# A fused attention and mixture-of-experts kernel: the second batch's projections move into the first attention, and attention's output is computed untransposed

## The diff under test

Batch 1's layer norm, transposes, keys and values are issued during and after batch 0's attention, in banks that the FFN uses later, with part of the work buffers as scratch; `fill` matmuls there go from 35 to 17. The first `body` has no attention work before its scores, which stay at step 6. Attention's output is computed with the queries on the partitions (`E` is the stationary operand, 36 matmuls of 128 columns instead of 12 of up to 512), so its copy and its transposes go. `Y2_h` and `Y2_l` are doubled, and the copy of their second half goes. The high part of the down weights is made by GpSimd instead of ScalarE, and their centring is cut in two. The high part of the up weights is made before the first exponentials. In the later passes the layer norm, powers and residual of the FFN's end are a step or so earlier.

```diff
-        Y2_h, Y2_l = sb("Y2_h", [P, T], F32R), sb("Y2_l", [P, T], F32R)
+        Y2_h, Y2_l = sb("Y2_h", [P, 2, T], F32R), sb("Y2_l", [P, 2, T], F32R)
...
+        def front_bank(b, h, what):
+            return (UB if what == "keys" else GB)[h] if b == 1 else SC[h]
+
+        def gate_bank(b, h):
+            return [DB, GB[2]][h] if b == 0 else SC[1 - h]
...
+            sp.dma_start(X[:, 1, :, :], xt[1]).then_inc(x_second, 16)
             sp.dma_start(Wd_s[:, 0:NR, :], wd.rearrange("e i h -> (e i) h").rearrange("(c p) h -> p c h", p=P)
                          ).then_inc(wd_loaded, 16)
...
# GpSimd
+            pow_ln1(1, 0)
+            pow_ln1(1, 1)
             pow_attention(0, 0)
-            pool.wait_ge(wd_upper, 1)
-            lower_down(0, NC // 2)
+            key_products(1, 0)
+            key_products(1, 1)
             pow_ln2(0, 0)
             pow_attention(0, 1)
-            lower_down(NC // 2, NC - 1)
-            lower_down(NC - 1, NC, LASTC).then_inc(wd_split, 1)
+            pool.wait_ge(down_centred, 1)
+            split_down(0, DOWN_CUT)
             pow_ln2(0, 1)
-            pow_ln1(1, 0)
-            pow_ln1(1, 1)
-            key_products(1, 0)
-            key_products(1, 1)
+            pool.wait_ge(down_centred, 2)
+            split_down(DOWN_CUT, NC - 1)
+            split_down(NC - 1, NC, LASTC).then_inc(wd_split, 1)
...
# TensorE
-            def attend(b, h, j0, j1):
+            def attend(b, h):
 
                 pe.wait_ge(vp_ready, NH * b + h + 1)
                 if h == 1:
                     pe.wait_ge(ez_ready, b + 1)
-                end = TPH * (h + 1)
-                for j in range(j0, j1):
-                    u = UNITS.index((h, j))
-                    c0 = UNIT_COL[u]
-                    last = nc.tensor.matmul(SC[1 - h][:, c0:HALF], VP[:, u, :],
-                                            E[:, UNIT_AT[u]:UNIT_AT[u] + HALF - c0], start=j == 0, stop=j == end - 1)
-                if j1 == end:
-                    last.then_inc(pv_ps, 1)
-
-            def oT(b, h):
-                pe.wait_ge(o_ev, NH * b + h + 1)
-                transposes(SC[1 - h], lambda t: OT[:, (h * TPH + t) * P:(h * TPH + t + 1) * P]).then_inc(oT_ps, 1)
+                for t in range(TPH):
+                    js = range(TPH * h + t + 1)
+                    for j in js:
+                        u = UNITS.index((h, j))
+                        at = UNIT_AT[u] + t * P - UNIT_COL[u]
+                        last = nc.tensor.matmul(SC[1 - h][:, t * P:(t + 1) * P], E[:, at:at + P], VP[:, u, :],
+                                                start=j == 0, stop=j == js[-1])
+                last.then_inc(pv_ps, 1)
...
+                if s == 2:
+                    pe.wait_ge(wT_ready, 2)
...
-                        if first and k == 0:
-                            weightsT(f, 0, alone=True)
-                            keys(b, 0)
-                            projections(f, 3)
-                        if first and k == 2:
-                            projections(f, 4)
...
+                        down(f, k + 4 - LAG_D, first)
                         sum_all(b)
-                    if k == 8:
-                        attend(b, 1, 0, 2)
-                        oT(b, 0)
-                        attend(b, 1, 2, NT)
-                    if k == 9:
-                        oT(b, 1)
+                    if k == at + 1:
+                        attend(b, 0)
+                    if k == at + 2:
+                        attend(b, 1)
...
             fill(5)
-            attend(0, 0, 0, TPH)
             sum_all(0)
-            attend(0, 1, 0, 2)
-            oT(0, 0)
-            attend(0, 1, 2, NT)
-            oT(0, 1)
-            fill(14)
+            attend(0, 0)
+            attend(0, 1)
+            yT(1, 0)
+            yT(1, 1)
+            fill(6)
             y2T(0, 0)
-            fill(14)
+            keys(1, 0)
+            values(1, 0)
+            keys(1, 1)
+            values(1, 1)
             pe.wait_ge(wgu_split, 2)
             projections(0, 0)
             y2T(0, 1)
+            fill(4)
             gate(0, alone=True)
             projections(0, 1)
-            yT(1, 0)
-            projections(0, 2)
+            weightsT(0, 0, alone=True)
+            weightsT(0, 1, alone=True)
...
# ScalarE
+            act.wait_ge(wu_loaded, 32)
+            nc.scalar.activation(Wu_h[:, :], Wu_s[:, :], ACT.Copy).then_inc(wu_upper, 1)
             for u in range(NU):
                 exps(0, u)
             factor(0)
-            act.wait_ge(wu_loaded, 32)
-            nc.scalar.activation(Wu_h[:, :], Wu_s[:, :], ACT.Copy).then_inc(wu_upper, 1)
-            evacuate(0, 0)
             o_squares(0, 0)
...
# VectorE, body and first attention
+                    if k == 20 and not first and not last:
+                        ffn_out(f - 1, 1)
                     if not (first and k < 2):
                         product(f, k)
...
-                    if k == (8 if last else 20) and not first:
+                    if k == 8 and last:
                         ffn_out(f - 1, 1)
...
             scale_values(0, 1)
+            ln1_variance(1, 0)
+            ln1_variance(1, 1)
             epsilon(0)
-            centre_down()
+            centre_down(0)
             x1(0, 0)
-            ln1_variance(1, 0)
+            centre_down(1)
             x1(0, 1)
-            ln1_variance(1, 1)
+            yT(1, 0)
+            yT(1, 1)
             y2T(0, 0)
...
```

More of the change, by code:

```diff
@@ L46 @@
 NSH = NC - NR
+DOWN_CUT = 6
 def rows(c):
@@ L167, in sandwich, with first_norm, second_norm_columns, key_scratch @@
         Wg_s, Wu_s = work[:, 0:FF], work[:, FF:2 * FF]
+        def first_norm(b):
+            return S[:, :, :].rearrange("p n (t d) -> p (n t) d", d=P) if b == 1 else Y
+        def second_norm_columns(b):
+            return TU[:, :, :].rearrange("p n t -> p (n t)") if b == 0 else YF[:, :]
+        def key_scratch(b):
+            flat = H[:, 2:4, :].rearrange("p n t -> p (n t)") if b == 1 else OT[:, :]
+            return flat.rearrange("p (t d) -> p t d", d=P)
         H_h, H_l = sb("H_h", [P, RING, HALF], F32R), sb("H_l", [P, RING, HALF], F32R)
@@ L315, in _ @@
             sp.dma_start(Wd_s[0:LASTC, NC - 1, :], swd[full * P:SHARED, :]).then_inc(wd_loaded, 16)
-            for b in range(1, NB):
-                sp.wait_ge(x_loaded, 16 * b)
+            for b in range(2, NB):
+                sp.wait_ge(x_loaded, 16 * (b - 1))
                 sp.dma_start(X[:, b, :, :], xt[b]).then_inc(x_loaded, 16)
@@ L422, in _, with split_down @@
             lower_gate_up(Wu_l, Wu_s, Wu_h).then_inc(wgu_split, 1)
-            def lower_down(c0, c1, r=P):
-                for c in range(c0, c1, 2):
-                    w = slice(c, min(c + 2, c1))
+            def split_down(c0, c1, r=P):
+                pairs = [slice(c, min(c + 2, c1)) for c in range(c0, c1, 2)]
+                for w in pairs:
+                    last = nc.gpsimd.tensor_copy(Wd_h[0:r, w, :], Wd_s[0:r, w, :])
+                step(last)
+                for w in pairs:
                     last = nc.gpsimd.tensor_tensor(Wd_l[0:r, w, :], Wd_s[0:r, w, :], Wd_h[0:r, w, :].bitcast(F32),
@@ L467, in body @@
                         lower(f - 1, STEPS + k - LAG_H, False)
-                    if k == (8 if last else 20) and not first:
+                    if k == (8 if last else 19) and not first:
                         ffn_pow(f - 1, 1)
@@ L521, in transposes, with yT @@
                 return last
-            def yT(b, h, alone=False):
-                if h == 0 and not alone:
+            def yT(b, h):
+                if h == 0 and b > 1:
                     pe.wait_ge(lg_ready, b)
-                if h == 1 and not alone:
+                if h == 1 and b > 1:
                     pe.wait_ge(wT_ready, NH * (b - 1) + 1)
                 pe.wait_ge(y_ready, NH * b + h + 1)
-                transposes(SC[h], lambda t: Y[:, h * TPH + t, :]).then_inc(yT_ps, 1)
+                transposes(front_bank(b, h, "y"), lambda t: first_norm(b)[:, h * TPH + t, :]).then_inc(yT_ps, 1)
             def keys(b, h):
@@ L533, in keys @@
                 pe.wait_ge(ylo, NH * b + h + 1)
-                split3(SC[h][:, :], A_h[:, :], A_l[:, :], YT_h[:, c], YT_l[:, c]).then_inc(kk_ps, 1)
+                split3(front_bank(b, h, "keys")[:, :], A_h[:, :], A_l[:, :], YT_h[:, c], YT_l[:, c]).then_inc(kk_ps, 1)
             def values(b, h, alone=False):
-                bank = [GB[2], DB][h] if alone else SC[h]
-                pe.wait_ge(klo, NH * b + h + 1)
+                bank = [GB[2], DB][h] if alone else front_bank(b, h, "values")
+                pe.wait_ge(ylo if b == 1 else klo, NH * b + h + 1)
                 if alone:
@@ L551, in scores @@
                     pe.wait_ge(klo, u + 1)
+                elif u == 0 and b == 1:
+                    pe.wait_ge(lg_ready, b)
+                    pe.wait_ge(klo, NH * (b + 1))
+                elif u == 1 and b == 1:
```

(169 more changed lines are left out.)

108 lines of the change are left out of this document (48 added, 60 removed).

## The program it belongs to

```python
x = L0_attn_x                                   # 4 batches x 1024 tokens x 128, float32
x = x + _layernorm(attn(_layernorm(x)))
x = x + _layernorm(ffn(_layernorm(x)))

def attn(x):
    q, k, v = x @ Wq + bq, x @ Wk + bk, x @ Wv + bv
    scores = where(causal, einsum('btd,bsd->bts', q, k) / sqrt(128), -1e30)
    e = exp(scores - max(scores, axis=(-2, -1)))          # one maximum and one sum per batch
    return einsum('bts,bsd->btd', e / sum(e, axis=(-2, -1)), v)

def ffn(x):                                     # 8 experts of 176, 2 of them per token, and 352 shared
    scores = softmax(x @ gate_w.T)
    topw, topi = top_k(scores, 2)               # weights divided by their sum, spread to wdense[t, e]
    eo = einsum('eti,eih->eth', silu(x @ wg[e]) * (x @ wu[e]), wd)
    return einsum('te,eth->th', wdense, eo) + (silu(x @ swg) * (x @ swu)) @ swd
```

## The kernel as it stood

| what | value |
|---|---|
| measured, median of 3 | 416.97 us (416.64 to 417.49) |
| profiled execution | 417.06 us, span 415.3 us |
| busy TensorE / VectorE / ScalarE / GpSimd | 371.1 / 265.7 / 267.1 / 215.3 us |
| chain that ended last, by engine | TensorE 66%, VectorE 16%, ScalarE 9%, issue 6% |
| 30.5 to 53.3 us (first attention's end) | TensorE busy 18.78 of 22.80 us, clock 1.00 |
| 53.3 to 83.6 us (first FFN, steps 0 to 6) | TensorE busy 24.29 of 30.30 us, clock 0.89 |
| 83.6 to 180.9 us (one pass from scores to scores) | TensorE busy 92.74 of 97.30 us, clock 1.00 |

### One profiled run, no edit

One profiled execution on the slowest core, in us unless ns is written; L12 is line 12 of the kernel. 1 busy time (PEld: TensorE's weight loads), 2 busy tenths in 40 slices (PEclk: granted clock), 3 DMA queues, 4 the chain that ended last, 5 costly groups with the idle time before them and its releaser, 6 DMA issues.

```text
span 415.3 us, 5554 instructions
## 1 busy us (share of the span) xinstructions
PE 371.1 (89%) x1658; PEld 280.1 (67%) x1658; DVE 265.7 (64%) x592; ACT 267.1 (64%) x669; POOL 215.3 (52%) x239
## 2 busy tenths in 40 slices
PE   3889768998999989998997799998899899999992
PEld 2565545775577868765675688775587787887881
DVE  5567644955459894955559585856456685674761
ACT  4553767656597966655796866656598756655552
POOL 3906733610478675411577665420386475576762
PEclk9999998899999999999999989999999899999998
DMA  7710002930130004630220002830120004662000
GB/s 217 220 52 2 1 0 65 217 101 27 52 101 2 0 26 143 162 106 9 68 78 2 25 27 67 212 104 26 51 103 0 25 27 130 184 206 68 11 15 25
DMA packets 27181, 30.72 MB, mean 74 GB/s; under 512 B 3048, under 2 KB 15824, under 8 KB 27152
## 3 DMA queue, kind: packets, MB, share of 16 engines
q1 hardware_dynamic: 26576, 30.24, 25.4%
q10 hardware_dynamic: 576, 0.13, 0.2%
HBM read 28.14 MB, written 2.23 MB: 73 GB/s over the span
## 4 chain that ended last, share of the span: by engine, by line
PE 66%; DVE 16%; ACT 9%; issue 6%; POOL 2%; POOLq 0%; DVEq 0%; ACTq 0%
PE SC L595 7%; PE GB L285 5%; PE GB L287 5%; PE GB L286 5%; PE UB L285 5%; PE UB L286 5%; PE UB L287 5%; PE DB L673 5%; PE DB L670 5%; PE DB L671 5%; PE SC L520 3%; ACT Y L853 3%; PE SC L563 2%; ACT E L892 2%; DVE work L1256 2%
## 5 line engine op out<-in xcount | busy, mean ns | idle before, releaser
L450 POOL TENSOR_TENSOR H_l<-work,H_h 128x512 fp32r<-128x512 f32 (+1 forms) x112 | 144.4, 1292 | 148.2 <-ACT H_h L922 116.4
L922 ACT ACTIVATE H_h<-work 128x512 fp32r<-128x512 f32 (+1 forms) x112 | 70.1, 626 | 15.4 <-DVE work L1269 14.2
L1256 DVE TENSOR_TENSOR work<-UB,WS 128x512 f32<-128x512 f32 x88 | 60.4, 686 | 22.8 <-PE UB L287 21.8
L928 ACT ACTIVATE GB<-GB 128x512 f32<-128x512 f32 x88 | 51.4, 587 | 34.1 <-PE GB L287 33.5
L1269 DVE TENSOR_TENSOR work<-work,GB 128x512 f32<-128x512 f32 x88 | 60.4, 687 | 12.4 <-ACT GB L928 6.5
L285 PE MATMUL GB<-Y_h,Wg_h 128*128 128x512 f32 (+1 forms) x112 | 48.1, 429 | 0.4 <-DVE Y_l L1187 0.4
L285 PE MATMUL UB<-Y_h,Wu_h 128*128 128x512 f32 (+1 forms) x112 | 45.8, 409 | 2.6 <-DVE work L1271 1.8
L670 PE MATMUL DB<-H_h,Wd_h 128*128 128x512 f32 (+1 forms) x112 | 45.8, 409 | 0.2
L673 PE MATMUL DB<-H_l,Wd_h 128*128 128x512 f32 (+1 forms) x112 | 44.9, 401 | 0.4 <-POOL H_l L450 0.4
L671 PE MATMUL DB<-H_h,Wd_l 128*128 128x512 f32 (+1 forms) x112 | 45.0, 401 | 0.0
L287 PE MATMUL GB<-Y_h,Wg_l 128*128 128x512 f32 (+1 forms) x112 | 44.9, 401 | 0.0
(11 more groups left out here) (207 smaller groups left out, 707.2 us busy)
## 6 DMA issues: line engine op xcount, KB each, us to landing
WS<-wT_rows SPq DMA_DIRECT2D x32, 256.0 KB, 4.1
WS<-wT_rows SPq DMA_DIRECT2D x16, 224.0 KB, 4.5
WS<-wT_rows SPq DMA_DIRECT2D x16, 192.0 KB, 3.7
WS<-wT_rows SPq DMA_DIRECT2D x16, 160.0 KB, 4.1
WS<-wT_rows SPq DMA_DIRECT2D x16, 128.0 KB, 4.3
out<-X SPq DMA_DIRECT2D x8, 256.0 KB, 2.3
X<-in_L_attn_x SPq DMA_DIRECT2D x3, 512.0 KB, 3.7
WS<-wT_rows SPq DMA_DIRECT2D x16, 96.0 KB, 3.4
```

The source lines that it names most:

```text
L450: nc.gpsimd.tensor_tensor(H_l[0:r, q, :], H[0:r, q, :], H_h[0:r, q, :].bitcast(F32), ALU.subtract).then_inc(lo_ready, 1)
L922: nc.scalar.activation(H_h[0:r, k % RING, :], H[0:r, k % RING, :], ACT.Copy).then_inc(hi_ready, 1)
L928: nc.scalar.activation(GB[s % 3][:, :], GB[s % 3][:, :], ACT.Silu).then_inc(s_ready, 1)
L1256: v.tensor_tensor(TU[:, s % 2, :], UB[s % 2][:, :], WS[:, w, :], ALU.mult).then_inc(u_used, 1)
```

## A guess before measuring

Chains were taken to bound the kernel until the second batch's first scores, TensorE from there on. The sum was 417 - 2 (front) - 4.5 (attention's output) - 1 (FFN residual) = 409.5 us, range 404 to 415.5.

## On the chip

The changed kernel takes 394.38 us (median of 4 runs, 393.66 to 395.74) against 416.81 us before.

What follows compares the result with a forecast made beforehand.

Steps and rivals of the forecast that it cites:

- moving the FFN's residual sum earlier: Later passes: gate matmuls wait 3.9 us for the FFN's residual; moving it earlier should return about 1 us.
- the bound of the later passes: From the second batch's first scores onward TensorE was taken as the limit, busy 92.74 of 97.30 us in one pass.
- Attention's untransposed output: Three passes: output without transposes was to save about 1.5 us in each, 4.5 us in all.
- The guess of 8.0 us for 36 matmuls: Attention's output: 36 matmuls of 128 columns, priced from the values' 0.89 us for four, were to take 8.0 us.
- 10.75 - 8.0 - 0.7: Attention's output per pass: old time, less new matmuls, less the sum going first; perhaps some slower weight switching besides.
- The moved front: First routed product to first scores: 9.97 us falls to 7.8 us without batch 1's work; about 2 us saved, perhaps 3.
- the same time: Prologue: the first gate matmuls, ending at 58.4 us before, were expected at about the same time after the change.
- its rival: First attention's added work delays gate and routing weights some 6 us, 36 matmuls save nothing: 419 us; slower given 0.09.
- A chain that the prediction held fixed: Prologue, gate to first routed product: picking experts, transposes and DRAM, 15.2 us, which the change was said to leave.
- the 0.29 us read from one row: First routed product to first scores: price per matmul, giving 7.8 us for some three steps of nine matmuls.
- The row that the prediction took for the first scores: End point of the stretch from the first routed product, which the prediction put at 9.97 us before the change.

## Review

### Why the prediction was wrong

The direction was right and the sum too small: 7.5 us forecast, 22.4 us measured. The main cause of the gain is the order inside the later passes: the FFN's residual and its power, the layer norm, the next batch's statistics and the low part of the second norm's transpose stand one to three steps earlier in their engines' streams. Put alone into the kernel before, this order took 11.2 us away (416.65 to 405.49 us); undone in the changed kernel, it cost 11.0 us (394.38 to 405.39 us).

- **The step that failed: that moving the FFN's residual sum earlier "should return about 1 us" of the 3.9 us for which the gate's matmuls waited on it.** The prediction itself had TensorE as the bound of the later passes, busy 92.74 of 97.30 us in one of them, and gave no reason why most of the wait should stay. With the residual and its power alone moved by a step, the kernel took 409.96 us, 7.0 us less (5.8 us by the profile, counted from the third attention's maximum to the end, where both waits lie), and the gate's wait was gone; about 3 of the 3.9 us came back, the rest went to the next waits in line. The power had stood on GpSimd behind a low part that waited 2.28 us for ScalarE; the residual stood behind the power, and the gate behind the residual.
- **The same wait had a second price that the sum left out.** After each of the two waits TensorE's granted clock was 0.72 to 0.75 over 6 us, for half of that at 0.50, with matmuls of 512 columns at 0.43 us instead of 0.23. With the residual moved alone it was 1.00 at both places. After the first wait, the next projections and transposes took 2.6 us instead of 4.2. From the third attention's maximum to the end TensorE's busy time fell by 2.9 us, half of the 5.8.
- **A wait the prediction did not read.** TensorE also waited 2.2 us, in the pass before last, for the low part of the second norm's transpose, which VectorE computed behind the next batch's statistics. With these two moved alone the kernel took 412.43 us, 4.5 us less; 3.4 us of TensorE's waits were gone from its profile, which from the second attention's maximum on was 3.3 us shorter. The change moved them by one to three steps in lines that the diff above does not show, and the prediction gave that nothing.
- **Attention's untransposed output was sized nearly right.** Forecast 4.5 us in three passes; alone it gave 4.8 us (411.81 us), and on top of the order 5.5 us (405.49 to 399.97 us), about 2.05 us in each of the three passes of the profiles. The guess of 8.0 us for 36 matmuls, read from the values' matmuls of the same shape, met 8.16 us. The forecast's own terms, 10.75 - 8.0 - 0.7, give 2.05 us a pass; what it took off beyond that, for slower weight switching, did not show.
- **The moved front was sized too small: 2 us forecast, 5.6 us measured**, the difference between the kernel with attention's output and the order changed but the front left where it was (399.97 us) and the whole change. This holds for all the rest of the change together; its parts were not run apart. In the profiles it lies only between the first two attentions, 67.34 to 62.30 us. The gate matmuls do come 2.4 us later counted from the first attention's maximum (56.49 - 30.26 = 26.2 us before, 56.46 - 27.82 = 28.6 after), where the forecast had the same time and its rival 6 us.
- **A chain that the prediction held fixed got shorter.** From the gate to the first routed product it took 15.2 us before and 11.2 us after. The two traces give a reason, which no run tests alone: before, the routing weights were ready at 64.13 us and their transposes ran at 65.67, behind batch 1's transposes and a step's projections, and VectorE's first routed product stood behind a product that waited 3.41 us for ScalarE; after, these transposes follow at once, and the product waits 1.19 us for the DMA of the weights. From that product to VectorE's first maximum of scores the time fell from 9.8 to 6.8 us; 2 to 3 us of this was forecast. The 27 matmuls of the three steps there took 6.3 us (68.96 to 75.25 us in the changed kernel), 0.23 us each, and not the 0.29 us read from one row, which was the first of its group. (The row that the prediction took for the first scores was their second tile; the maxima, at 83.50 and 76.21 us, are the like points.)

VectorE's first routed product and first maximum of scores after the FFN has begun (start us, us, engine, line, what, idle before and releaser), two lines of the kernel before and two of the changed kernel:

```profile
73.67 0.68 DVE L1256 TENSOR_TENSOR work<-UB,WS 128x512 f32<-128x512 f32 x1
...
83.50 0.68 DVE L1144 TENSOR_REDUCE nbias<-SC 128x1 f32<-128x512 f32 x1
```

```profile
69.43 0.69 DVE L1269 TENSOR_TENSOR work<-UB,WS 128x512 f32<-128x512 f32 x1 [1.19 <-DMA WS<-wT_rows]
...
76.21 1.21 DVE L1157 TENSOR_REDUCE nbias<-SC 128x1 f32<-128x512 f32 x2
```

Taken one on top of the other the parts are: order 11.2, attention's output 5.5, front and the rest 5.6 us. That they add up to the whole, 22.3 us, follows from how they are counted and proves nothing; the proof for the order is that it measures the same alone and undone, 11.2 and 11.0 us. By the profiles, counted from the first attention's maximum on, the three are 9.6, 6.5 and 4.8 us, so the ranking of the order holds either way, while the other two lie within the noise of each other.

### What to carry to other kernels

Where one engine is busy 95% of a stretch, list its remaining waits, with whatever runs at a lower clock behind them, and count most of each as time returned if the change feeds it earlier (here about 3 of 3.9 us, and as much again from the clock); small reorderings in a diff that is named after something else may be the larger part. Follow such a wait back through the in-order engines: here a power of four columns was late because it stood behind an unrelated instruction that was itself waiting. The price of a matmul form is well read from another group of the same shape in the same trace, and from a whole run of matmuls, not from the first of one.

### What the runs showed of the hardware

- In the profile of the kernel before, TensorE waited 1.2 us ahead of the last pass's gate, in a stretch where it was otherwise busy (13.18 of 14.30 us) at a granted clock of 1.00. Behind it the clock was 0.72 from 327.3 to 333.3 us, as a mean; with the wait gone it stayed at 1.00, and TensorE's busy time from the last attention's maximum to the end fell by 1.6 us (118.82 to 117.24), more than the wait itself. But the lower clock does not follow each time. Four of the profiled kernels have this wait; in two of them (attention's output alone, and the changed kernel with the order undone) it was 1.17 us and the clock over the 6 us behind it was 1.00. What decides it these runs do not show.

```profile
319.79 1.39 PE L612 MATMUL SC<-gwT_s,YF 128*128 128x8 f32 x11 [1.17 <-DVE X L1259]
```

```profile
319.80:325.80 6.00, 6.00 (x34) 5.24 (x35) 4.83 (x16) 4.05 (x6) 0.70 (x2) 1.00 0.16 46
```

- Up to the first attention's maximum the kernels issue the same 85 TensorE instructions, yet that point came between 27.7 and 30.9 us from profile to profile. In the profile before, matmuls of 512 columns came every 0.43 us up to 22.7 us and every 0.23 us after it; in the one after, the faster ones begin at 16.6 us. The 2.4 us between the two traces at this point lie within that spread and are not put down to the change. The Trainium skill, in "TensorE: Matmul & The Clock Gate", Part 1, says that the clock has two levels, 1.2 and 2.4 GHz, that the slow one is the default, and that the number of slow matmuls at the start varies from run to run. The durations in these traces fit that, with 0.43 against 0.23 us and the 3.2 us spread of the start; the profile's own granted clock does not show it, as it reads 1.00 over the whole first stretch of both.
